# Key weights' load moved to ScalarE's queue, and the first group's scale and shift moved to VectorE

## The chip, the cores and the metric

The kernel runs on one core of a Trainium2 chip. The metric is the device time of one execution in microseconds. The core has a matrix engine (TensorE, PE in the rows), VectorE (DVE), ScalarE (ACT), GpSimd (POOL) and SyncE (SP), which only issues DMA transfers here. The 16 DMA engines of the core are fed by queues; in this kernel SP's transfers run as queue q1 and ScalarE's as queue q10. Each engine works through its own list of instructions in order, and engines wait for each other through semaphores.

## The reference

Inputs: `x` and `ctx` (32 batches, 64 tokens, 128 features), a mask, two gates, and weights.

1. Cross attention with 16 heads of 64. `ctx` and the layer-normalised `x` (the latents) get a layer norm each, with scale and shift `g1, b1` for `ctx` and `g2, b2` for the latents. Queries come from the latents (`Wq`), keys and values from both (`Wkv`, keys in its first 1024 columns). Masked softmax over 128 keys, values mixed, times `Wout`, times `tanh(g_xattn)`, added to `x`.
2. A mixture of 8 experts: layer norm, router logits, the top two experts of each token with a capacity of 320 rows per expert and choice, a gated SiLU network of hidden width 512 in each expert, the weighted sum times `tanh(g_ffn)`, added.

## The kernel before

The kernel folds weights: for each head it computes A = Wq·Wkᵀ and Bw = Wv·Wout once, so that scores are (latents·A)·tokensᵀ. Tokens are worked on in 8 groups of 4 batches; a group's tile `tok` has `ctx` in partitions 0 to 63 and `x` in partitions 64 to 127, 4 × 128 values each. The loop over groups runs on all engines with an order written out by hand; experts follow after it, then the output is gathered.

The change lies in the start, ahead of the loop.

- **SP** issues, in this order: the query weights `wq_sb` (line 349, 512 KB), the first group's `tok` and mask (line 350 calls `load_tok`, lines 337 to 342; 128 + 128 KB), the key weights (line 351, 512 KB), four broadcasts of the scales and shifts into `affine` (lines 353 and 355), the second group's tokens, the value weights, and more.
- **TensorE** (lines 882 to 903) runs `keep_clock(9)`, nine transposes of the identity whose result nobody reads; waits for `in_q`; transposes the query weights (`transpose_w(0)` and `(1)`, eight of them, line 845); runs `keep_clock(14)`; waits for `in_k`; transposes the key weights (eight); `keep_clock(6)`; waits for ScalarE's four copies; combines the weights (`combine_weights`, line 863, 16 products); `keep_clock(6)`; transposes the first group's tokens (line 851, waits for `tok_done`); `keep_clock(8)`; waits for `ab_lo` and `lat_lo`, VectorE's four and one results; and starts the projections (line 837). The numbers of filler transposes are fixed.
- **VectorE** (lines 1207 to 1217) takes the statistics of the first group's tokens (line 1161), normalises them (`ln_normalise`, line 1174), then computes the low parts of A (`ab_rest`, four times, line 1184), then `lat_rest` (line 1182), which the projections wait for.
- **GpSimd** (lines 523 to 530) computes 1/sqrt of the first group's variance (`ln_rstd`), waits for `in_affine`, scales and shifts the first group's `tok` (`ln_gain`, line 511; `ln_shift`, line 516), and goes on with `ln_rstd(1)`, which waits for the second group's statistics.
- **ScalarE** (lines 682 to 698) copies the turned weights out of PSUM (`copy_wt`, line 656), issues three small transfers (lines 684 to 686), and rounds A (`ab_round`, line 674) and the latents (`lat_round`, line 661).

Of the kernel before, what the change touches and what calls it, by code (L numbers as in the profile page):

```python
# [13 lines left out]
ALU = mybir.AluOpType  # L14
# [3 lines left out]
P = 128  # L18
B, S, D = 32, 64, 128
HEADS, DH = 16, 64  # L20
# [10 lines left out]
GB = 4  # L31
# [20 lines left out]
def flamingo_block(nc, x, ctx_in, mask, g_xattn, g_ffn, g1, b1, g2, b2, Wq, Wkv, Wout,  # L52
# [7 lines left out]
    with ExitStack() as ctx:  # L60
        def sb(name, shape, dt=F32, scope=ctx):
            return scope.enter_context(nc.sbuf_tensor(name, shape, dt))
# [8 lines left out]
        def sem(name):  # L71
            return ctx.enter_context(nc.semaphore(name))
# [24 lines left out]
        affine = sb("affine", [P, 2, D])  # L97
# [47 lines left out]
        with ExitStack() as second:  # L145
# [7 lines left out]
            tok = sb("tok", [P, 2, GB, D], F32, second)  # L153
# [5 lines left out]
        with ExitStack() as first:  # L159
# [3 lines left out]
            wkv_sb = sb("wkv_sb", [P, 2 * HEADS * DH], F32, first)  # L163
# [44 lines left out]
        in_q, in_k, in_v, in_wout = sem("in_q"), sem("in_k"), sem("in_v"), sem("in_wout")  # L208
        in_affine, in_small = sem("in_affine"), sem("in_small")
# [10 lines left out]
        normed_done, scaled_done, tok_done = sem("normed_done"), sem("scaled_done"), sem("tok_done")  # L220
# [68 lines left out]
        def query_bank(n, k):  # L289

            if isinstance(n, int) and n == 0:
                return (q_bank[0], q_bank[1], tr_bank, px_bank)[k % 4]
            return q_bank[k % 2]
# [41 lines left out]
        def _(sp):  # L335
            def load_tok(n, p):
                sp.dma_start(tok[0:S, p], ctx_in[n * GB:(n + 1) * GB].rearrange("b s d -> s b d")
                             ).then_inc(in_tok[p], 16)
                sp.dma_start(tok[S:P, p], x[n * GB:(n + 1) * GB].rearrange("b s d -> s b d")
                             ).then_inc(in_tok[p], 16)  # L340

                sp.dma_start(mask_u8[:, p], mask[n * GB:(n + 1) * GB].rearrange("b s -> (b s)").unsqueeze(0)
                             ).then_inc(in_tok[p], 16)
# [4 lines left out]

            sp.dma_start(wq_sb[:], Wq).then_inc(in_q, 16)
            load_tok(0, 0)  # L350
            sp.dma_start(wkv_sb[:, 0:HEADS * DH], Wkv[:, 0:HEADS * DH]).then_inc(in_k, 16)
            for j, g in enumerate((g1, b1)):
                sp.dma_start(affine[0:S, j], g.partition_broadcast(S)).then_inc(in_affine, 16)
            for j, g in enumerate((g2, b2)):
# [91 lines left out]
        def _(pool):  # L446
# [54 lines left out]
            def ln_rstd(n):  # L501
                pool.wait_ge(stats_step, n * 2 * GB + 2 * GB)
                apart(pool)
                pool.tensor_scalar(var_adj[:], moments[:, :, 1], var_scale[:, 0:1], var_eps[:, 0:1],
                                   ALU.mult, ALU.add).then_inc(rstd_step, 1)
                pool.wait_ge(rstd_step, n * 2 + 1)
                pool.tensor_tensor(rstd[:], var_adj[:], minus_half[:], ALU.pow).then_inc(rstd_step, 1)

            def ln_gain(n, p):
                pool.wait_ge(normed_done, n + 1)  # L510
                pool.tensor_tensor(tok[:, p], tok[:, p], affine[:, 0:1, :].broadcast_to((P, GB, D)),
                                   ALU.mult).then_inc(scaled_done, 1)

            def ln_shift(n, p):
                pool.wait_ge(scaled_done, n + 1)
                pool.tensor_tensor(tok[:, p], tok[:, p], affine[:, 1:2, :].broadcast_to((P, GB, D)),
                                   ALU.add).then_inc(tok_done, 1)
# [4 lines left out]

            ln_rstd(0)
            pool.wait_ge(in_affine, 4 * 16)
            ln_gain(0, 0)
            ln_shift(0, 0)
            ln_rstd(1)
            ln_gain(1, 1)
            ln_shift(1, 1)
# [123 lines left out]
        def _(act):  # L653
            def copy_wt(k):
                act.wait_ge(wt_done, k + 1)
                act.copy(flat(w_t[:, 4 * k:4 * k + 4]), setup_bank(k)[:]).then_inc(wt_copied, 1)
# [20 lines left out]
            def copy_q(n, p, k):  # L677
                act.wait_ge(q_done, n * 8 + k + 1)
                act.copy(q[:, p, :, 2 * k:2 * k + 2, :].rearrange("p b h s -> p h b s"),
                         query_bank(n, k)[:].rearrange("p (h b s) -> p h b s", h=2, b=GB)).then_inc(q_copied, 1)  # L680

            for k in range(4):
                copy_wt(k)
            act.dma_start(gate_sb[:], gate_w).then_inc(in_small, 16)
# [472 lines left out]
        def _(dve):  # L1157
# [13 lines left out]
            def ln_normalise(n, p):  # L1171
                dve.wait_ge(rstd_step, n * 2 + 2)
                for b in range(GB):
                    ins = dve.tensor_scalar(tok[:, p, b], tok[:, p, b], moments[:, b, 0:1], rstd[:, b:b + 1],
                                            ALU.subtract, ALU.mult)
                ins.then_inc(normed_done, 1)
# [19 lines left out]
            def group_mask(n, p):  # L1196

                dve.tensor_scalar(mask_g[0:1, p].rearrange("a b s -> a (b s)"), mask_u8[:, p], MASKED, MASKED,
                                  ALU.mult, ALU.subtract).then_inc(mask_ready, 1)

            def ab_rest(k):
                dst = A if k < 4 else Bw
                h0 = 8 * (k % 4 // 2) + k % 2
                rest(dst[:, 1, h0:h0 + 7:2], setup_bank(k)[:].rearrange("p (h d) -> p h d", h=4),
                     dst[:, 0, h0:h0 + 7:2], ab_hi, k + 1, ab_lo, SCALE if k < 4 else None)
# [3 lines left out]
            dve.wait_ge(mask_cleared, 1)  # L1209
            group_mask(0, 0)  # L1210
            ln_normalise(0, 0)
            for k in range(4):
                ab_rest(k)
            lat_rest(0, 0, r_bank)
# [267 lines left out]
```

## Time and profile before

| | us |
|---|---|
| three timed runs | 418.42, 418.23, 417.2 (median 418.23) |
| the profiled execution, its own time | 417.49 |
| its span, first to last instruction | 415.7 |

| engine | busy us | share of the span |
|---|---|---|
| PE | 377.0 | 91% |
| DVE | 304.6 | 73% |
| ACT | 296.2 | 71% |
| POOL | 204.2 | 49% |

The 1.8 us between span and time lie around the instructions. The start, up to the first projection, takes 15.1 us of the span. Times in the rows are counted from the span's start. A chain of waits is read from the last instruction back: at each step it names what released that step.

### The profile page before, as it was taken

The numbers are of one execution on the slowest core, as the hardware profiler recorded it, in microseconds if no ns is written. First come the engines' busy times: TensorE is split into PE (matmuls) and PEld (weight loads), VectorE is DVE, ScalarE is ACT, GpSimd is POOL, SyncE is SP. The second block draws the span as 40 slices with busy tenths as digits, with TensorE's granted clock in tenths as the row PEclk, the third lists the DMA queues.
The fourth block names the chain that finished last, engine by engine and source line by source line (L and its number), as shares of the span: only waits on it lengthen the run. The fifth ranks groups of instructions, "written<-read, shape, count | busy, mean of one in ns | idle before, by whom it ended". The sixth has DMA issues, their size and how long they took to land.

```text
span 415.7 us, 8891 instructions
## 1 busy us (share of the span) xinstructions
PE 377.0 (91%) x2830; PEld 346.3 (83%) x2830; DVE 304.6 (73%) x827; ACT 296.2 (71%) x962; POOL 204.2 (49%) x267
## 2 busy tenths in 40 slices
PE   7989899999999999999999999887799999999900
PEld 7977789899899889889889878676699998999900
DVE  2537667778878878888876776868777776777757
ACT  3669888888888888888888867646666666666540
POOL 5435525445674674764772653635103443455471
PEclk9999999999999999999999999996999999999975
DMA  6369000021143142130030030054501111220076
GB/s 188 104 130 154 27 0 2 25 73 45 39 122 96 45 134 75 44 107 13 13 102 14 16 114 2 14 156 149 179 0 48 51 55 51 60 64 27 20 228 203
DMA packets 38581, 31.06 MB, mean 75 GB/s; under 512 B 2952, under 2 KB 34961, under 8 KB 38544
## 3 DMA queue, kind: packets, MB, share of 16 engines
q1 hardware_dynamic: 34304, 24.82, 22.3%
q0 software_dynamic: 2304, 4.20, 3.1%
q10 hardware_dynamic: 1936, 1.58, 1.2%
q8 instruction: 19, 0.31, 0.3%
q14 instruction: 18, 0.15, 0.1%
HBM read 18.51 MB, written 12.62 MB: 75 GB/s over the span
## 4 chain that ended last, share of the span: by engine, by line
PE 72%; DVE 10%; POOL 5%; issue 5%; DMA 4%; ACT 3%; POOLq 0%; DVEq 0%; ACTq 0%; SPq 0%
PE q L837 14%; PE pxb L837 12%; PE sc L928 12%; PE yb L837 11%; PE tr L937 6%; PE sc L837 6%; DMA xe<-x_slots 2%; POOL probs L534 2%; DVE px L1182 2%; DVE part L1440 2%; PE sc L924 2%; PE q L880 1%; DMA y_pick<-y_tokens 1%; PE tr L1064 1%; PE rb L851 1%
## 5 line engine op out<-in xcount | busy, mean ns | idle before, releaser
L706 ACT ACTIVATE probs<-sc,neg_max 128x128 f32<-128x128 f32 x256 | 90.6, 366 | 33.6 <-DVE neg_max L1226 32.0
L534 POOL TENSOR_TENSOR probs<-probs,rsums 128x512 f32<-128x512 f32 x64 | 66.7, 1043 | 50.6 <-DVE rsums L1231 50.5
L618 POOL DMA_INDIRECT y_tokens<-ye,row_i x35 | 37.1, 1060 | 64.0 <-DMA y_tokens<-ye,row_i 23.4
L928 PE MATMUL sc<-XT,q 128*128 128x128 f32 x512 | 67.6, 275 | 0.0
L928 PEld LDWEIGHTS sc<-XT,q 128*128 128x128 f32 x512 | 62.7, 193 | 0.1
L837 PE MATMUL pxb<-probs_t,X 128*128 128x512 f32 x192 | 60.3, 422 | 2.0 <-DVE px L1182 1.9
L1226 DVE TENSOR_REDUCE neg_max<-sc 128x4 f32<-128x512 f32 x64 | 44.2, 691 | 21.8 <-PE sc L928 16.6
L837 PE MATMUL q<-lat_t,A 128*128 128x256 f32 x360 | 57.0, 295 | 1.1 <-DVE lat_t L1182 0.9
L837 PE MATMUL yb<-px,Bw 128*128 128x256 f32 x384 | 56.8, 286 | 0.7 <-ACT yt L723 0.5
L1182 DVE TENSOR_TENSOR probs_t<-tr,probs_t 128x512 fp32r<-128x512 f32 x64 | 43.9, 686 | 12.9 <-ACT probs_t L714 11.7
L706 ACT ACTIVATION_READ_ACCUMULATOR probs<-sc,neg_max 128x1 f32 x256 | 52.1, 204 | 0.0
L802 ACT ACTIVATE silu<-sc 128x320 f32<-128x320 f32 x64 | 28.0, 438 | 33.5 <-PE q L837 33.4
L837 PEld LDWEIGHTS yb<-px,Bw 128*128 128x128 f32 x384 | 50.0, 191 | 1.1 <-issue 0.7
L837 PEld LDWEIGHTS q<-lat_t,A 128*128 128x128 f32 x360 | 46.5, 190 | 1.5 <-DVE lat_t L1182 1.2
L1407 DVE TENSOR_TENSOR hid_full<-silu,q 128x320 f32<-128x320 f32 x64 | 31.2, 487 | 22.3 <-ACT silu L802 22.2
L1182 DVE TENSOR_TENSOR px<-pxb,px 128x512 fp32r<-128x512 f32 x64 | 43.6, 681 | 1.9 <-ACT px L719 1.9
L719 ACT CAST px<-pxb 128x512 fp32r<-128x512 f32 x64 | 38.5, 602 | 5.6 <-PE pxb L837 3.2
L937 PE MATMUL tr<-ident,probs 128*128 128x128 f32 x256 | 39.3, 276 | 3.5 <-POOL probs L534 3.2
L837 PE MATMUL sc<-xe_t,ewt 128*128 128x320 f32 x192 | 41.0, 322 | 0.5 <-DVE xe_t L1182 0.3
L837 PE MATMUL q<-xe_t,ewt 128*128 128x320 f32 x192 | 38.5, 309 | 0.0
L714 ACT CAST probs_t<-tr 128x512 fp32r<-128x512 f32 x64 | 37.9, 593 | 0.7 <-PE tr L937 0.5
L571 POOL DMA_INDIRECT x_slots<-xn,slot x32 | 32.5, 1014 | 11.5 <-issue 7.9
(191 smaller groups left out, 724.9 us busy)
## 6 DMA issues: line engine op xcount, KB each, us to landing
x_slots<-empty SPq DMA_DIRECT2D x1, 2580.0 KB, 16.9
xe<-x_slots SPq DMA_DIRECT2D x8, 322.5 KB, 3.6
y_tokens<-empty SPq DMA_DIRECT2D x2, 1024.0 KB, 6.5
ew_early<-in_L_ffn_wi_gate_dram SPq DMA_DIRECT2D x5, 256.0 KB, 2.9
ew_early<-in_L_ffn_wi_up_dram SPq DMA_DIRECT2D x5, 256.0 KB, 3.3
ew_early<-in_L_ffn_wo_dram SPq DMA_DIRECT2D x5, 256.0 KB, 4.1
tok<-in_ctx_dram SPq DMA_DIRECT2D x8, 128.0 KB
tok<-in_x_dram SPq DMA_DIRECT2D x8, 128.0 KB
```

The source lines that it names most:

```text
L534: pool.tensor_tensor(probs[:, i % 2], probs[:, i % 2], rsums[:, i % 2].unsqueeze(2).broadcast_to((P, PAIRS, P)), ALU.mult).then_inc(norm_d ...
L571: pool.indirect_dma_start(x_slots, bass.IndirectOffsetOnAxis(slot[:, p, i:i + 1], 0), xn[:, p, c], None, bounds_check=SLOTS - 1, oob_is_er ...
L618: pool.indirect_dma_start(y_tokens, bass.IndirectOffsetOnAxis(row_i[:, p, c:c + 1], 0), ye[:, p, c], None, bounds_check=TOP_K * N - 1, oob ...
L706: act.activation(probs[:, r, j], sc_bank[r][:, j * P:(j + 1) * P], ACT.Exp, bias=neg_max[:, r, j:j + 1], accum_out=sums[:, r, j:j + 1]).th ...
L714: act.copy(probs_t[:, i % 2, 0], tr_bank[:]).then_inc(tr_hi, 1)
L719: act.copy(flat(px[:, p, 0, b, 8 * hf:8 * hf + 8]), px_bank[:]).then_inc(px_hi, 1)
L837: mm = pe.matmul(o, w(a), v(b), start=start and t == 0, stop=stop and t == 2, **kw)
L928: mm = pe.matmul(s[:, j], flat(q[:, p, b, h:h + 2]), XT[:, p, b], start=False, stop=j == PAIRS - 1, skip_group_check=True)
L937: mm = pe.transpose(tr_bank[:, j * P:(j + 1) * P], probs[:, i % 2, j], ident[:])
L1182: dve.tensor_tensor(out_lo, full, hi.bitcast(F32), ALU.subtract).then_inc(done, 1)
L1226: dve.tensor_reduce(neg_max[:, i % 2], sc_bank[i % 2][:].rearrange("p (j k) -> p j k", j=PAIRS), AX_X, ALU.max, negate=True).then_inc(max_ ...
L1407: dve.tensor_tensor(hid_full[:, u % 4], silu[:, u % 2], q_bank[u % 2][:, 0:CAP], ALU.mult).then_inc(hid_done, 1)
```

## The change

ScalarE's program begins with the transfer of the key weights, ahead of its first copy; SP no longer issues it, and its later transfers move up one place. The first group's multiplication with the scale and addition of the shift are two VectorE instructions between `ln_normalise(0, 0)` and the four `ab_rest`; GpSimd no longer does them, but keeps its wait for `in_affine`. The second of the two waits for the first by a semaphore, the first for the normalised tokens and for `in_affine`. Later groups are scaled and shifted by GpSimd as before.

```diff
@@ sync
             sp.dma_start(wq_sb[:], Wq).then_inc(in_q, 16)
             load_tok(0, 0)
-            sp.dma_start(wkv_sb[:, 0:HEADS * DH], Wkv[:, 0:HEADS * DH]).then_inc(in_k, 16)
             for j, g in enumerate((g1, b1)):
@@ gpsimd
             ln_rstd(0)
             pool.wait_ge(in_affine, 4 * 16)
-            ln_gain(0, 0)
-            ln_shift(0, 0)
             ln_rstd(1)
@@ scalar
+            act.dma_start(wkv_sb[:, 0:HEADS * DH], Wkv[:, 0:HEADS * DH]).then_inc(in_k, 16)
             for k in range(4):
                 copy_wt(k)
@@ vector
             ln_normalise(0, 0)
+            dve.wait_ge(in_affine, 4 * 16)
+            dve.wait_ge(normed_done, 1)
+            dve.tensor_tensor(tok[:, 0], tok[:, 0], affine[:, 0:1, :].broadcast_to((P, GB, D)), ALU.mult
+                              ).then_inc(scaled_done, 1)
+            dve.wait_ge(scaled_done, 1)
+            dve.tensor_tensor(tok[:, 0], tok[:, 0], affine[:, 1:2, :].broadcast_to((P, GB, D)), ALU.add
+                              ).then_inc(tok_done, 1)
             for k in range(4):
                 ab_rest(k)
```

## Rows read from the trace of the kernel before

**Rows 1.** The page's chain that ended last, shares by engine.

```profile
PE 72%; DVE 10%; POOL 5%; issue 5%; DMA 4%; ACT 3%; POOLq 0%; DVEq 0%; ACTq 0%; SPq 0%
```

**Rows 2.** The same chain in order of time: start us, us, what.

```profile
2.31 2.18 PE q L880 x9
4.48 1.91 PE sc L845 x8
...
13.64 0.45 PE rb L851 x4
...
14.52 0.43 DVE lat_t L1182
```

**Rows 3.** TensorE's timeline: start, us, engine, line, what, count.

```profile
4.43 1.97 PE L845 MATMUL sc<-ident,wq_sb 128*128 128x128 f32 x8
6.19 2.23 PE L880 MATMUL q<-ident 128*128 128x128 f32 x14
8.25 0.60 PE L845 MATMUL tr<-ident,wkv_sb 128*128 128x128 f32 x4
8.69 0.60 PE L845 MATMUL pxb<-ident,wkv_sb 128*128 128x128 f32 x4
```

**Rows 4.** Timeline of SP's queue.

```profile
0.72 0.40 SPq L349 DMA_DIRECT2D wq_sb<-in_L_xattn_Wq_dram  x1
1.18 0.72 SPq L337 DMA_DIRECT2D tok<-in_ctx_dram  x1
3.14 0.36 SPq L351 DMA_DIRECT2D wkv_sb<-in_L_xattn_Wkv_dram  x1
```

**Rows 5.** DMA issues around 0.7 and 3.1: the last number is issue to landing.

```profile
wq_sb<-in_L_xattn_Wq_dram SPq DMA_DIRECT2D x1, 512.0 KB, 3.7
...
wkv_sb<-in_L_xattn_Wkv_dram SPq DMA_DIRECT2D x1, 512.0 KB, 4.2
```

**Rows 6.** Windows: stretch, length, busy of five engines, granted clock, DMA share, GB/s.

```profile
2.50:3.50 1.00, 1.00 (x6) 1.00 (x6) 0.00 (x0) 0.00 (x0) 0.94 (x5) 1.00 0.96 387
```

**Rows 7.** DMA queues from 9.3 to 12.9 us, the only row: packets, MB.

```profile
q1 hardware_dynamic: 794, 0.80, 79.4%
```

**Rows 8.** DMA queues from 12.9 to 16 us: the row of the second queue.

```profile
q10 hardware_dynamic: 304, 0.01, 5.8%
```

**Rows 9.** Timeline of ScalarE and of its queue.

```profile
0.72 1.28 ACT L656 ACT_TABLE_LOAD   x1 [0.72 <-PEq L1472]
5.58 0.59 ACT L656 COPY w_t<-sc 128x512 f32<-128x512 f32 x1 [3.57 <-PE sc L845]
...
9.33 0.60 ACTq L684 DMA_DIRECT2D gate_sb<-in_L_ffn_gate_w_dram  x1
```

**Rows 10.** Timeline of VectorE; brackets: idle before, releaser.

```profile
5.75 0.87 DVE L1161 BATCH_NORM_STATS2 stats<-tok 128x6 f32<-128x128 f32 x4 [5.75 <-DMA mask_u<-in_mask_BxS_bk_dram]
6.66 0.38 DVE L1169 BATCH_NORM_AGGREGATE moments<-stats 128x2 f32<-128x6 f32 x4
...
8.78 1.12 DVE L1174 TENSOR_SCALAR tok<-tok,moments,rstd 128x128 f32<-128x128 f32 x4 [1.57 <-POOL rstd L507]
11.94 1.29 DVE L1184 SCALAR_TENSOR_TENSOR A<-sc,A 128x512 fp32r<-128x512 f32 x2 [2.05 <-ACT A L674]
...
13.74 0.68 DVE L1184 SCALAR_TENSOR_TENSOR A<-pxb,A 128x512 fp32r<-128x512 f32 x1
```

**Rows 11.** Timeline of GpSimd.

```profile
10.04 1.26 POOL L511 TENSOR_TENSOR tok<-tok,affine 128x512 f32<-128x512 f32 x1 [1.30 <-DVE tok L1174]
11.38 1.27 POOL L516 TENSOR_TENSOR tok<-tok,affine 128x512 f32<-128x512 f32 x1
```

**Rows 12.** Instructions that write `part`: duration min/median/max in ns.

```profile
L1445 DVE TENSOR_TENSOR part<-part,y_pick x1: 691/691/691, 408.0 to 408.0; 128x512 f32<-128x512 f32 x1
```

**Rows 13.** Windows, columns as in Rows 6, around the groups' end.

```profile
277.00:283.70 6.70, 3.88 (x31) 2.99 (x29) 5.34 (x14) 3.70 (x8) 5.15 (x9) 1.00 1.01 303
283.70:290.50 6.80, 5.48 (x32) 4.79 (x30) 5.87 (x26) 4.43 (x9) 2.64 (x4) 0.50 0.17 59
```

## The prediction

> **What bounds the kernel now.** I read the page's chain first: 72% of it is TensorE [rows 1], so a delay or a gain at the start reaches the end unless something else ends a wait later. Then the chain in order of time over the start [rows 2] and TensorE's timeline [rows 3]. From 2.31 us on it is TensorE without a break: nine fillers, eight transposes of the query weights, the fixed filler of 14, the transposes of the key weights. The only transfer that TensorE waits for is the query weights': issued at 0.72 and landed 3.7 us later, at 4.42 [rows 4, 5]; its first transpose starts at 4.43 [rows 3]. The key weights were issued at 3.14 and landed 4.2 us later, at 7.34 [rows 4, 5], while TensorE comes to them at 8.25, when its filler is through [rows 3]. So `in_k` has 0.9 us of slack, and an earlier landing of the keys saves nothing: the filler's number is fixed and stands in front of them. The scale and shift don't bind either: GpSimd is done at 11.38 + 1.27 = 12.65 [rows 11], TensorE comes to the first group's tokens only at 13.5 or so, after six fillers (on the chain at 13.64 [rows 2]). Both things that the change makes earlier were early enough.
>
> **The key weights on ScalarE's queue.** What goes: 0.36 us of SP's issue time; the affine and later transfers are issued about 0.4 us earlier. Nobody waits for them at the start: before, the multiplication with the scale was released by VectorE's normalising, not by its loads [rows 11], and that ends at 8.78 + 1.12 = 9.90 [rows 10]. Worth nothing. What comes: ScalarE issues at about 0.72, when its program starts, and loads its table (1.28 us) behind the issue of some 0.6 us; it is ready at about 2.7 and has its first copy at 5.58 [rows 9]. Free, by 2.9 us of cover.
>
> What moves is the load's place among the transfers. Before, the DMA engines carry the query weights alone at first, at 387 GB/s from 2.5 to 3.5 us [rows 6], near their full share (0.96); 524 KB at 387 GB/s is 1.35 us. Now the keys' 524 KB are issued in the same moment. From both sides: if all keys stand behind the queries, the queries land as before (+0); if all stand ahead, or the queues take turns packet by packet so that both end together, the queries land up to 1.35 us later. I take +1.2: equal turns from an equal start, less one of the eight 4 KB packets per engine. The tokens are issued after 0.72 in either order [rows 4], so they are behind the keys or share with them, and land 1.35 us later: VectorE's statistics start at 5.75 + 1.35 = 7.10 [rows 10].
>
> What the trace shows of two queues: ScalarE issued a transfer at 9.33 [rows 9]; up to 12.9 q1 moved 794 packets and q10 none [rows 7]; from 12.9 on q10 moved 304 [rows 8]. So a second queue is no lane of its own: it waited behind what SP had issued before. The Trainium skill ("DMA: Bandwidth & Descriptors", Issuing engines are not separate DMA queues) says that transfers from different engines run on the same 16 DMA engines and interleave, and that issuing from several saves only issue time. The trace agrees that the second queue gains nothing, but 3.6 us with nothing of q10 is order of issue rather than interleaving. By the page's rule the queries are late by about 1.2, by the order of issue alone by 0 or 1.35; the sum below is the same +0.7 by either, and only its place differs.
>
> **TensorE's delay** is smaller than the landing's. Before, the eight transposes stand 1.76 / 8 = 0.22 us apart (4.43 to 6.19), the pace of the lower clock level, 1.2 GHz, although the column shows 1.00; the keys' four stand 0.44 / 4 = 0.11 apart (8.25 to 8.69), 2.4 GHz. The 14 fillers take 2.06 us (6.19 to 8.25): 4.7 at 0.22 and 9.3 at 0.11 [rows 3]; the pace changes at 6.19 + 1.03 = 7.22. Now the transposes start at 5.63; until 7.22 there is time for 7.2 of them, the rest take 0.09, the 14 fillers 1.54: the keys' transposes start at 8.85 instead of 8.25, +0.60. Half of the 1.2 is given back because the wait takes time in which TensorE worked at half pace. Everything behind it on the chain (ScalarE's copies, the combining, its rounding of A) moves by 0.60. The keys have landed by about 5.8, under 8.85.
>
> **Scale and shift on VectorE.** Removed: 1.26 + 1.27 us of GpSimd [rows 11], which then only waits for the second group's statistics. Added: two 128x512 operations on SBUF operands, 0.69 us each by the only row of that form [rows 12]; a semaphore hand-over on VectorE itself costs 0.04 (6.62 to 6.66 [rows 10]), two of them. In before's own time this is 9.90 + 0.04 + 0.69 + 0.04 + 0.69 = 11.36, inside the 2.05 us in which VectorE idles ahead of the first `ab_rest` at 11.94 [rows 10]: it would be free with 0.6 us to spare, and hand over the tokens 1.3 us earlier to someone who isn't there yet. But the tokens are late: 11.36 + 1.35 = 12.71, and `ab_rest(0)` is wanted at 11.94 + 0.60 = 12.54. VectorE is 0.2 late; behind it stand the four `ab_rest`, 0.60 apart, then `lat_rest`, which TensorE's projections wait for. The last `ab_rest` ended at 14.42 [rows 10], moves by 12.71 + 0.04 - 11.94 = 0.8 to 15.23, and `lat_rest` starts there instead of at 14.52 [rows 2]: +0.7. TensorE comes to the tokens at 14.1, they are ready at 12.7.
>
> **Sum.** +0.60 on TensorE's side, +0.7 on VectorE's, the later decides: +0.7. The profiled execution took 417.49 (span 415.7): this gives 418.2. Its time lies below the median of the runs, 418.23, within their 417.2 to 418.42; over their mean, 418.0, the sum is 418.7, which is what I forecast. A measurement here can't tell less than about 0.3% (1.25 us) from no change, so the forecast counts as no change.
>
> **Rivals.**
> 1. The keys line up behind the queries (order of issue, SP first; ScalarE's table load taken before the issue has the same result). TensorE's side +0. For it: rows 7 and 8. The tokens are still late by up to 1.35, so VectorE is late by 12.71 + 0.04 - 11.94 = 0.8 and the sum stays at +0.7; if the tokens get between, down to 0. 418.0 to 418.7. No change.
> 2. Slower. TensorE's pause: its first nine fillers end at 4.48 [rows 2], and now it stands still until 5.63, where before it worked without a break from 2.31. The pace rose at 7.22 behind unbroken work. If the pause puts the rise off, transposes, 14 fillers and keys' transposes run at 0.22: 5.63 + 22 × 0.22 = 10.5 instead of 8.25 is +2.2, up to +3.0 with the keys' eight. So 420.2 to 421.0. It decides once the rise comes more than 1.1 us later than 7.22, each microsecond costing 0.5. That the clock follows TensorE's pauses is seen later: after a stretch with 3.88 of 6.70 us busy the granted clock is 0.50 for 6.8 us [rows 13]. Against: the pause is 1.2 in the 4.9 us from 2.3 to 7.22, a share of 0.24 against 0.42 there. The Trainium skill ("TensorE: Matmul & The Clock Gate", Part 1) says that activity releases the throttle and that the moment differs from run to run of one kernel; no run here shows the second.
> 3. Faster. The half-pace stretch of 283.7 to 290.5, where TensorE has 5.48 us of work [rows 13], falls elsewhere when all before it moves: up to 2.7 us less, though other engines are busy on much of the chain there. With +0.7 from the start it counts as faster from 2.0 saved on: 416.0 to 416.7. Nothing in the change aims at it, and a start moved by 0.7 doesn't alter the work ahead of it.
>
> **Chances.** Forecast 0.46 (418.7, own range 418.2 to 419.4). Rival 1 0.24. Rival 2 0.18. Rival 3, with a reason I haven't seen, 0.12. The forecast and rival 1 are nearly all "same", with 0.02 above the bound; of rival 3 0.02 ends within it: faster 0.10, same 0.70, slower 0.20. The range goes from rival 1 without loss on the lowest run, 417.2, to the lower part of rival 2, 420.4.
>
> **What would show it.** The landing of the query weights: 5.6 or so says turns were shared, 4.4 rival 1. TensorE's first transpose of them starts there; the key weights' must start 0.9 us or more after their landing. The spacing of the transposes shows when the pace changes; later than 8.3 is rival 2. The tokens' statistics at 7.1, the new additions ending at 12.7, the first `ab_rest` straight behind them with no idle time. GpSimd idle between its `rstd` and the second group. The first projection at 15.8 instead of 15.1. The forecast is wrong if that projection starts before 15.1, or if its shift and the shift of the end differ by over 1 us.

## The result and the profile after

The changed kernel takes 418.91 us (median of 20 executions, 417.57 to 421.67), the kernel before, run beside it, 417.48 (20 executions, 416.0 to 419.41). The ratio is 1.0041 with a 95% interval of 1.0024 to 1.0059: some 1.7 us slower, more than the 0.7 that was forecast (1.4 us by the medians). The interval excludes a ratio of 1; its lower end, 0.24%, lies below the 0.3% that the prediction took as the least that can be told from no change. The ratios of this document are taken over executions within 1.5% of the same kernel's fastest, which leaves out three of the twelve executions of one experiment.

The profiled execution of the changed kernel took 421.19 us (span 419.4), one of the five of the twenty above 420.4. Its difference of 3.7 us to the execution that was profiled before is therefore not the median's. It may show the mechanism stronger than the usual execution has it.

The chain in order of time over the start, of the changed kernel (start us, us, what). Lines have moved up by two: L843 is before's L845, L878 is L880.

```profile
0.72 5.34 DMA wq_sb<-in_L_xattn_Wq_dram
6.05 0.04 issue
6.10 1.97 PE sc L843 x8
8.07 2.99 PE q L878 x14
11.05 0.85 PE tr L843 x4
11.91 0.51 PE pxb L843 x4
...
17.60 0.43 DVE lat_t L1180
...
18.17 1.66 PE q L835 x12
```

Against [rows 2, 3]: the query weights land 1.64 us later, at 6.06 instead of 4.42. The 14 fillers take 2.99 us where they took 2.02, that is 0.21 each throughout: all at half pace, that is at 1.2 GHz as the prediction reads the spacing. The key weights' transposes start at 10.85, at half pace too until 11.93. The low part of the latents is at 17.60 instead of 14.52, +3.08, and so is the first projection, at 18.17 instead of 15.09.

The transfers: the changed kernel's DMA issues around 0.7 (last number: issue to landing).

```profile
wkv_sb<-in_L_xattn_Wkv_dram ACTq DMA_DIRECT2D x1, 512.0 KB, 5.6
wq_sb<-in_L_xattn_Wq_dram SPq DMA_DIRECT2D x1, 512.0 KB, 5.3
```

Its windows over the same time, columns as in Rows 6:

```profile
2.50:3.50 1.00, 1.00 (x6) 1.00 (x6) 0.00 (x0) 0.00 (x0) 0.94 (x5) 1.00 0.70 225
3.50:4.50 1.00, 0.99 (x5) 0.58 (x3) 0.00 (x0) 0.00 (x0) 0.85 (x9) 1.00 1.00 389
```

Both weights land together, 5.3 and 5.6 us after an issue in the same moment. From 2.5 to 3.5 the engines moved 225 GB/s where the query weights alone had 387 [rows 6]; then 389.

The queues of the changed kernel from 3.5 to 5.0 (packets, MB, share):

```profile
q10 hardware_dynamic: 72, 0.29, 48.2%
q1 hardware_dynamic: 85, 0.30, 51.6%
```

They take equal turns. The order of issue, which before's rows 7 and 8 seemed to show, doesn't hold for two transfers issued together.

TensorE, VectorE and ScalarE's queue in the changed kernel's timeline:

```profile
0.72 0.42 ACTq L679 DMA_DIRECT2D wkv_sb<-in_L_xattn_Wkv_dram  x1
1.17 1.28 ACT L653 ACT_TABLE_LOAD   x1 [1.17 <-PEq L1477]
...
6.10 1.97 PE L843 MATMUL sc<-ident,wq_sb 128*128 128x128 f32 x8 [1.61 <-DMA wq_sb<-in_L_xattn_Wq_dram]
...
7.65 0.87 DVE L1159 BATCH_NORM_STATS2 stats<-tok 128x6 f32<-128x128 f32 x4 [7.65 <-DMA mask_u<-in_mask_BxS_bk_dram]
...
11.91 0.69 DVE L1212 TENSOR_TENSOR tok<-tok,affine 128x512 f32<-128x512 f32 x1
12.64 0.69 DVE L1215 TENSOR_TENSOR tok<-tok,affine 128x512 f32<-128x512 f32 x1
...
14.92 1.29 DVE L1182 SCALAR_TENSOR_TENSOR A<-sc,A 128x512 fp32r<-128x512 f32 x2 [1.59 <-ACT A L671]
```

TensorE stands still for 1.61 us ahead of the query weights, a wait that was not there. VectorE has the two additions done at 13.33 and then idles for 1.59 until the first part of A: here they cost nothing, because TensorE is later still. The tokens' statistics start at 7.65 instead of 5.75, 1.9 later. The table load behind the issue costs nothing: it ends at 2.45, before the first copy is due.

After the start the difference holds through attention: the last projections start at 237.1 instead of 234.1. The first expert input is loaded, on the chain, from 297.95 instead of 293.75, +4.2, and of this 0.5 is given back by the end (span 419.4 instead of 415.7). The 1.1 us more come in the turn from attention to experts, where the granted clock of the changed kernel's execution is at half for longer; windows of the changed kernel:

```profile
285.00:295.20 10.20, 8.26 (x41) 7.40 (x42) 7.68 (x30) 5.76 (x11) 4.77 (x5) 0.50 0.32 105
295.20:302.00 6.80, 5.04 (x37) 3.67 (x35) 6.58 (x11) 5.58 (x10) 1.75 (x5) 1.00 0.43 128
302.00:305.50 3.50, 3.33 (x16) 3.36 (x17) 0.89 (x2) 0.75 (x2) 0.00 (x0) 0.51 0.87 282
```

13.7 us at half instead of 6.8 [rows 13]. The experiments' profiles have such stretches too: 17.1 us in the two others with a late rise at the start, 3.4 to 13.7 in the rest. Single profiles don't say whether this part belongs to the change or to the execution, but the mean granted clock is on record for the timed executions. The changed kernel's twenty have 0.971 on average, the profiled one 0.966; 98 executions of the kernel before, timed beside the experiments, have 0.970. So the usual execution of the changed kernel has no more of them, and the 1.1 us belong to the profiled one. (Ahead of the first rise there is no record of the clock, so this mean doesn't hold the slower start.)

### The profile page after: what moved, and what is told of

Its sections match the earlier page's. It is cut to its first block, busy times and chain, and to the rows that moved or that the text cites. A ratio compares the mean times of both kernels' runs of the same rounds, so it can differ in the third digit from the quotient of the medians.

```text
span 419.4 us, 8891 instructions
## 1 busy us (share of the span) xinstructions
PE 380.9 (91%) x2830; PEld 350.7 (84%) x2830; DVE 305.8 (73%) x829; ACT 296.6 (71%) x962; POOL 201.8 (48%) x265
## 4 chain that ended last, share of the span: by engine, by line
PE 73%; DVE 9%; POOL 5%; issue 5%; DMA 4%; ACT 2%; POOLq 0%; DVEq 0%; SPq 0%
PE q L835 14%; PE pxb L835 12%; PE sc L926 12%; PE yb L835 11%; PE sc L835 6%; PE tr L935 6%; POOL probs L531 2%; DVE px L1180 2%; PE sc L922 2%; DVE part L1445 1%; DMA wq_sb<-in_L_xattn_Wq_dram 1%; DMA y_pick<-y_tokens 1%; PE q L878 1%; PE tr L1062 1%; DMA xe<-x_slots 1%
## 6 DMA issues: line engine op xcount, KB each, us to landing
x_slots<-empty SPq DMA_DIRECT2D x1, 2580.0 KB, 17.1
```

## The experiments

Theory Q: the whole cost comes from the key weights being in transfer beside the query weights. TensorE gets its first data late (L), pauses, and the pause puts off its rise from 1.2 to 2.4 GHz (P); late tokens on VectorE come second (D). Rivals: the additions on VectorE cost (V), or the longer half-pace stretches (M). The first projection (line 837 of before, 15.09 us there) is the mark at which the start's cost is read. The moment of full pace is where the trace's record of the granted clock begins (7.27 in the kernel before); it agrees with the place at which the spacing of the transposes halves. Single profiles place a mechanism; the ratio comes from the timed executions, 10 to 12 of each experiment beside 29 to 35 of the kernel before, and is uncertain by 0.25 to 0.4%.

**Each half alone.**

First the diff's sync and scalar parts only:

```diff
@@ sync
-            sp.dma_start(wkv_sb[:, 0:HEADS * DH], Wkv[:, 0:HEADS * DH]).then_inc(in_k, 16)
@@ scalar
+            act.dma_start(wkv_sb[:, 0:HEADS * DH], Wkv[:, 0:HEADS * DH]).then_inc(in_k, 16)
```

> The kernel before with the key weights' load alone moved to ScalarE's queue; scale and shift stay on GpSimd. Theory Q (the queue is the whole cost, through the query weights' landing at 6.05 instead of 4.42 and TensorE's late rise to full pace): ratio to before 1.004, as the changed kernel's 1.0041; query weights land at 5.8 to 6.1, full pace comes later than 9. Rival V (VectorE's two additions cost as well or cost it all): ratio 1.000 to 1.002. Rival M (the longer half-pace stretches around 285 to 305 are the cost, by chance of the executions): no relation to the edit, ratio near 1.000.

Measured: 1.005 [1.001, 1.009], over nine executions with a median of 418.42, against 417.57.

```profile
wq_sb<-in_L_xattn_Wq_dram SPq DMA_DIRECT2D x1, 512.0 KB, 5.1
...
17.90 1.67 PE L837 MATMUL q<-lat_t,A 128*128 128x256 f32 x12
```

Query weights landed 5.1 us after issue (at 5.8), full pace came at 11.5, the first projection at 17.90. The profiled execution, 424.41, was among the kernel's slowest, so only its start is read. The nine scatter widely: six lie between 417.7 and 419.4 with a mean granted clock of 0.968 to 0.975, three between 420.7 and 423.7 with 0.966 to 0.970. By the medians the ratio is only 1.002, and for this experiment M isn't excluded.

Then the diff's gpsimd and vector parts only:

```diff
@@ gpsimd
-            ln_gain(0, 0)
-            ln_shift(0, 0)
@@ vector
...
+            dve.tensor_tensor(tok[:, 0], tok[:, 0], affine[:, 0:1, :].broadcast_to((P, GB, D)), ALU.mult
...
+            dve.tensor_tensor(tok[:, 0], tok[:, 0], affine[:, 1:2, :].broadcast_to((P, GB, D)), ALU.add
...
```

> The kernel before with scale and shift of the first group on VectorE alone; the key weights stay on SP's queue in their old place. Theory Q: ratio 1.000 (0.999 to 1.001); the two additions end at 11.4 in the before's time, the first A part still starts at 11.9 behind idle time of VectorE of 0.5, the first projection at 15.1 if full pace comes at the same time. Rival V: 1.002 or more, and the first A part starts straight behind the additions.

Measured: 1.0005 [0.9973, 1.0037], median 417.86. Of its timeline:

```profile
10.03 0.69 DVE L1212 TENSOR_TENSOR tok<-tok,affine 128x512 f32<-128x512 f32 x1
10.75 0.69 DVE L1215 TENSOR_TENSOR tok<-tok,affine 128x512 f32<-128x512 f32 x1
11.47 0.69 DVE L1182 SCALAR_TENSOR_TENSOR A<-sc,A 128x512 fp32r<-128x512 f32 x1
...
14.72 1.67 PE L835 MATMUL q<-lat_t,A 128*128 128x256 f32 x12
```

The additions end at 11.44, as worked out, and A follows straight behind at 11.47: not the 0.5 us of idle time that was expected, since in this execution full pace came at 6.67 and TensorE was earlier. The key weights' transposes and the first projection both start 0.37 before the kernel before's, so the additions put nothing off. The start's delay thus comes with the queue's half, 17.90, and not with VectorE's, 14.72. The ratios point the same way, but their intervals overlap, and by themselves they don't exclude V. M is no account of the changed kernel's 1.0041: its granted clock is no lower than the kernel before's over the timed executions (0.971 and 0.970).

**The pause.** First the changed kernel, in which TensorE is given fillers until the query weights land:

```diff
-            keep_clock(9)
+            keep_clock(17)
```

> The changed kernel with 17 filler transposes instead of 9 ahead of the query weights, so that TensorE is at work until they land (8 more at 0.22 us are 1.8 us; the pause was 1.6). Theory P (the pause puts the rise to full pace off): full pace comes between 5.7 and 9 again, the key weights' transposes start at 9.1 to 9.6 instead of 10.85 to 11.05, and the ratio to before is 1.002 (+0.8 us), below the changed kernel's 1.0041. Rival L (only the late landing costs, the rise is chance): ratio 1.004 as the changed kernel or slightly more, and full pace comes at 9 to 12 again.

Measured: 1.0027 [1.0002, 1.0053], median 418.48.

```profile
5.98 1.63 PE L843 MATMUL sc<-ident,wq_sb 128*128 128x128 f32 x8
7.45 1.69 PE L878 MATMUL q<-ident 128*128 128x128 f32 x14
8.98 0.60 PE L843 MATMUL tr<-ident,wkv_sb 128*128 128x128 f32 x4
```

The query weights are just as late (5.2 us after issue), but full pace comes at 7.17, the fillers take 1.53 us instead of 2.99, and the key weights' transposes start at 8.98 instead of 10.85. The first projection is at 15.98 instead of 18.17. The ratio lies below the changed kernel's, as P has it, though the intervals overlap.

Then the other way round, in the kernel before: the pause without a late load.

```diff
-            keep_clock(9)
+            keep_clock(2)
```

> The kernel before with 2 filler transposes instead of 9 ahead of the query weights; all loads as before. The query weights land at 4.3 to 4.4, and TensorE stands still for some 1.6 us until then, as long as in the changed kernel, with no load late. Theory P (the pause puts the rise to full pace off): full pace comes at 8 or later, the key weights' transposes start at 8.7 to 9.3 (22 transposes at up to 0.22 from 4.4), ratio 1.001 to 1.003. Rival L (only the late landing costs): full pace at 5.7 to 7.3, key weights at 8.2 or before, ratio 1.000.

Measured: ratio 0.9983 [0.9951, 1.0014], median 417.79. The start went as P says: a pause of 1.1 us, then

```profile
4.12 1.97 PE sc L845 x8
6.09 2.99 PE q L880 x14
9.08 0.84 PE tr L845 x4
```

on its chain, all at half pace, full pace at 9.74, the first projection at 16.14, +1.05. But the timed executions are not slower, where +0.1 to +0.3% was expected; only the lower end of that is inside the interval. The profiled execution, 420.94, is the slowest of the twelve, so its late rise may not be usual for them. This is the one expectation of P that missed. That a pause moves the rise is seen in every profile: with TensorE at work without a break from 2.3 us on, full pace came at 5.2 to 7.3 us (nine experiments and the kernel before); in the three kernels with a pause at 9.74, 11.51 and 11.93. How much of the median that is worth stays open.

**Queue or moment.** ScalarE issues the key weights, but only once the query weights have landed.

```diff
+            act.wait_ge(in_q, 16)
             act.dma_start(wkv_sb[:, 0:HEADS * DH], Wkv[:, 0:HEADS * DH]).then_inc(in_k, 16)
```

> The changed kernel, but ScalarE waits for the query weights' landing before it issues the key weights. Theory Q (the moment of the issue costs, not the queue): query weights land at 4.3 to 4.4, the tokens' statistics start at 5.8, the key weights land at 7.5 to 8.3 beside the affine loads, TensorE comes to them at 7.9 to 8.4: ratio 1.000 (up to 1.001). Rival (ScalarE's queue is slow in itself, as its small transfer issued at 9.33 that began at 12.9): key weights land after 9 and the ratio is 1.002 or more.

Measured: 0.9995 [0.9962, 1.0027], median 418.39 against 418.38. The interval just touches the changed kernel's. Issued at 4.27, landed 3.8 us later:

```profile
4.29 1.80 PE L844 MATMUL sc<-ident,wq_sb 128*128 128x128 f32 x8
...
8.14 0.66 PE L844 MATMUL tr<-ident,wkv_sb 128*128 128x128 f32 x4 [0.51 <-DMA wkv_sb<-in_L_xattn_Wkv_dram]
```

The first projection is at 15.03. The same queue costs nothing that can be seen at another moment. It isn't the queue, it is what the load runs beside.

**Late tokens.** The key weights straight behind the query weights, both on SP, ahead of the tokens; with scale and shift on VectorE, then on GpSimd.

```diff
             sp.dma_start(wq_sb[:], Wq).then_inc(in_q, 16)
+            sp.dma_start(wkv_sb[:, 0:HEADS * DH], Wkv[:, 0:HEADS * DH]).then_inc(in_k, 16)
             load_tok(0, 0)
-            sp.dma_start(wkv_sb[:, 0:HEADS * DH], Wkv[:, 0:HEADS * DH]).then_inc(in_k, 16)
```

> Scale and shift on VectorE; the key weights are issued by SP straight behind the query weights, ahead of the first group's tokens. The query weights then land at 4.4 and TensorE has no pause. Theory Q: full pace early, the tokens land 1.0 to 1.35 later (statistics at 6.8 to 7.1), VectorE's additions end at 12.4 to 12.7 and the first A part is 0.5 to 0.8 late: ratio 1.001 to 1.002 (+0.4 to +0.7). Rival (the tokens have slack on VectorE after all): 1.000. Rival N (a load beside the query weights costs in either queue): 1.004.

Measured: 1.0008 [0.9978, 1.0038], median 418.12. 

> The kernel before with the key weights issued by SP straight behind the query weights, scale and shift on GpSimd. Theory D: tokens land late (statistics at 7.4), GpSimd ends the shift at 14.2 to 14.4, the four low parts of A go ahead from 11.4, and the tokens' transposes wait for GpSimd: first projection at 15.8 to 16.1, as with VectorE's additions (15.96); the late tokens cost on either engine. Rival V (only the place on VectorE costs): first projection at 15.1 and ratio 1.000.

Measured: 1.0008 [0.998, 1.0036], median 417.83. First projections at 15.96 and 16.02. The query weights landed 3.3 and 3.6 us after issue, undelayed: a load behind them in the same queue leaves them alone. The tokens' statistics started at 7.42 and 7.38, and the start was 0.9 us later than before's on either engine; in the timed executions 1.0008 can't be told from nothing. With GpSimd, TensorE waits for the shift:

```profile
13.03 1.27 POOL L516 TENSOR_TENSOR tok<-tok,affine 128x512 f32<-128x512 f32 x1
...
14.35 0.66 PE L851 MATMUL rb<-ident,tok 128*128 128x128 f32 x4 [1.09 <-POOL tok L516]
```

With VectorE, A waits behind the additions. That is best seen where TensorE is early: the changed kernel with 17 fillers and then 4 instead of 14.

> The changed kernel with 17 fillers ahead of the query weights and 4 instead of 14 between them and the key weights, which have landed by 6.3. Theory D (once TensorE is early, VectorE's late tokens and the parts of A queued behind the additions decide, as at 15.42 for the latents' low part in the kernel with 17 and 14): TensorE comes to the key weights 1.1 us earlier, at 7.9, and the first projection stays at 15.9 to 16.0; ratio 1.002 to 1.003. Rival T (TensorE's own work still decides): first projection at 14.9, ratio below 1.000.

Measured: 1.0016 [0.999, 1.0041], median 418.16. Its chain:

```profile
10.49 1.12 DVE tok L1172 x4
...
11.72 0.70 DVE tok L1212
...
12.45 0.69 DVE tok L1215
13.14 2.39 DVE A L1182 x4
15.53 0.34 DVE lat_t L1180
...
16.01 1.07 PE q L835 x7
```

TensorE has come to the key weights at 7.27, 1.7 us earlier than with 14 fillers, and the first projection stays at 16.01. This is the forecast's second step, alone: VectorE from the normalising to the latents' low part without a gap.

**Fewer fillers**, the lead to a faster kernel: 8 with VectorE's additions, 8 without, and 4 without.

```diff
-            keep_clock(14)
+            keep_clock(8)
```

> Scale and shift on VectorE, key weights in their old place on SP, and 8 fillers instead of 14 between the query and the key weights' transposes. Theory: the key weights have landed at 7.3, TensorE comes to them 0.66 us earlier (6 at 0.11, more where the pace is still half), the additions end at 11.4 and are not in the way by more than 0.2: ratio 0.9984 (-0.4 to -1.0 us). Rival (VectorE's additions now bind, or the lost fillers put the pace's rise off): 1.000 or more.

Measured: 0.997 [0.9938, 1.0002], median 417.59 against 418.38. 

> The kernel before with 8 fillers instead of 14, scale and shift on GpSimd. TensorE comes to the tokens at 12.7 to 12.9, GpSimd ends the shift at 12.65: ratio 0.9984 as the kernel with VectorE's additions. Rival (GpSimd's later end makes TensorE wait, so VectorE's additions are worth something here): 0.999 to 1.000, above the other by 0.3 us or more.

Measured: 0.9966 [0.9933, 1.0000], median 417.04. 

> The kernel before with 4 fillers instead of 14 between query and key weights. If the 8 fillers' ratio of 0.9966 is real: TensorE waits for the key weights' landing at 7.6 to 8.1, the first projection is at 14.8 to 15.1, and the ratio is again 0.996 to 0.998. If it was chance: 1.000.

Measured: 0.9994 [0.997, 1.0017], median 417.01 against 417.13. In all three TensorE now waits for the key weights; of the chain of the first of them:

```profile
3.13 4.93 DMA wkv_sb<-in_L_xattn_Wkv_dram
8.05 0.04 issue
8.10 0.67 PE tr L843 x4
```

The wait is 1.4 to 1.6 us, the first projections are at 14.99, 15.03 and 14.80, 0.1 to 0.3 before 15.09. The landing that the forecast took from one execution, 4.2 us after issue, is the shortest seen with the key weights in their old place: these have 4.7 to 5.0, two others 4.5 and 4.7. So fewer fillers gain at most 0.3 through the keys in such executions. The three intervals reach to 1.000 or past it, and the kernel with 4 fillers came out at 0.9994, not at the 0.996 to 0.998 that it should have had if the 8 fillers' ratio were real; a gain is not shown, and VectorE's additions make no difference that can be seen (0.997 against 0.9966). No kernel tried here is shown to beat the one before.

## Why the prediction was right or wrong

- **The key weights are not waited for, the query weights are.** Held. Only the size of the slack was one execution's: 0.9 us with full pace at 7.27 and the keys landed 4.2 us after issue, but 0.2 in the kernel with VectorE's half alone, with full pace at 6.67 and a landing after 4.5.
- **The query weights land later because the keys take turns with them.** Held in kind: equal turns, both landing together. The term was mis-sized: 5.1 to 5.3 us after issue in the four kernels with these loads against 3.3 to 3.7 in all others, +1.64 between the two main profiles, where +1.2 was taken. Twice the bytes at 387 GB/s was the sum's basis, and the two transfers together moved only 225 from 2.5 to 3.5.
- **Half of the delay is given back, because the wait falls into the slow time.** This step failed in the changed kernel's profile. It took the rise at 7.22 for a fixed moment. With the pause it came at 11.93 and the keys' transposes at 10.85, +2.6 instead of +0.60. By the prediction's own sign, a rise later than 8.3, this was rival 2, given 0.18; its price of +2.2 to +3.0 has the +2.6 in it, and the latents' low part is at +3.08. Its time, 420.2 to 421.0, is near the profiled 421.19, but only five of the twenty executions lie above 420.4. What was held against it, that the pause was a smaller share of idle time than the one ahead of the half-pace stretch at 283.7, was no guide: pauses of 1.1 to 1.6 us at the start all went with a late rise. By the prediction's own terms TensorE's side passes VectorE's once the rise is some 0.4 us late, not 1.1: 0.60 plus half of it is then over the 0.8 of `ab_rest`. With the pause filled the step held, in the experiment with 17 and 14 fillers: +0.73 at the keys behind a landing 1.5 later.
- **VectorE's additions end too late and push A and the latents' part to +0.7.** Not in the changed kernel, where they had 1.59 us to spare behind the later TensorE. In three kernels in which TensorE was early (17 and 14 fillers, 17 and 4, keys second) it came as worked out, with +0.9 for +0.7: the tokens landed 1.7 us later, not 1.35.
- **The sum.** Forecast +0.7, measured 1.0041, some +1.7. The time lies in the range (418.91 for 418.7, in 417.2 to 420.4), but that it comes so close is luck: the base of three executions, 418.0, lay 0.5 above the 417.48 of twenty, and this hid a good part of the missing 0.7 to 1.0. The size of the difference didn't hold; it lies between the forecast's case and rival 2.
- **Rival 1** (order of issue) didn't occur; rows 7 and 8 of before were no guide to two transfers issued in the same moment. Why the second queue stood still there isn't settled. **Rival 3** didn't occur.
- On the Trainium skill: "DMA: Bandwidth & Descriptors", Issuing engines are not separate DMA queues, has the transfers interleave on the same 16 engines; the runs agree, with 85 and 72 packets side by side. "TensorE: Matmul & The Clock Gate", Part 1, says that activity releases the throttle and that the moment differs between runs of one kernel. The profiles agree with the first: 5.2 to 7.3 without a pause, 9.7 and later with one. No kernel was profiled twice, but kernels in which TensorE had the same work up to the rise had it at 5.23 to 7.27.

## What to carry to other kernels

Before a load is issued earlier, look at which load is waited for first: at the start the transfers share one rate, and what is pulled beside the load that TensorE needs next takes its time from it. A slack read from one execution is one draw; take the landing's spread before building on it. And where a filler covers a known wait for a load, a load that comes later needs more of it: here a landing 1.64 us later cost 2.6 us where the pause also put off the rise to full pace, and 0.73 where it was filled.

## What was not expected of the hardware

- Two 512 KB loads issued in the same moment on two queues moved 225 GB/s in the microsecond in which one alone moved 387, and landed 5.3 and 5.6 us after issue instead of 3.7 for one.
- The column of the granted clock shows 1.00 from the first microsecond, while transposes stand 0.22 apart until 7.2 and 0.11 after: before the first rise the pace must be read from the spacing.
- In three experiments (the changed kernel with 17 and 14 fillers, keys after queries, the kernel before with 4 fillers) the granted clock fell to half for 3.4 us at about 26 to 28 us, in the first group of attention. With these 4 fillers a first projection that was 0.3 us early had become 1.0 us late by the last copy of the latents (204.6 against 203.6). How long the clock is at half goes with the time: of the 98 executions of the kernel before, the 23 with a mean granted clock of 0.966 or less took 419.6 us on average, the 14 with 0.975 or more 416.4. That makes a start that is 1 us better or worse hard to find in the end time.
